# Expert result rows scattered by token from GpSimd, and the order of the last stage

## The edit

The rows in `xbuf` become 130 fp32 words wide: the 128 words of data lie between two words that hold the place of the token's result (a filler elsewhere). VectorE reads those places from each loaded pass (`destinations`). GpSimd scatters the result rows of a pass directly to `ytok`, in order of tokens, three per pass in between its low parts from the third pass on, the remaining ones after the last pass; seven output buffers instead of two. The store to `ybuf`, its zeroing and the gathers are gone; eight plain loads (`fetch`) read `ytok`. Rows are loaded into three buffers instead of two, and `load_up` stands ahead of `load_rows` in the queue. In the last stage the statistics, the power and the centre go block by block instead of in four rounds, `affine` and `gate` are apart, the gate is one SiLU on ScalarE, and blocks have three buffers instead of two. Weighing of blocks 0 and 1 moves behind the loop.

```diff
+            def fetch(n):
+                sp.dma_start(yg[:, n, :, :].rearrange("p k c -> p (k c)"),
+                             ytok[0:2 * B * T, :].rearrange("(p n r) c -> p n (r c)", p=P, n=TAUS)[:, n, :]).then_inc(s_gathered[n], 16)
...
             for c in range(LEAD - 1, NT):
                 i = c - LEAD
+                if 0 <= i < PASSES - 2:
+                    load_up(i + 2)
                 if -1 <= i < PASSES - 3:
                     load_rows(i + 3)
                 if 0 <= i < PASSES - 2:
-                    load_up(i + 2)
-                if 0 < i <= PASSES:
-                    store(i - 1)
-                if 0 <= i < PASSES - 2:
                     load_down(i + 2)
+            for i in range(RING):
+                sp.wait_ge(s_rows_out[i], 16 * BLK * len(range(i, PASSES, RING)))
+            for n in range(TAUS):
+                fetch(n)
...
-                    nc.gpsimd.indirect_dma_start(xbuf, bass.IndirectOffsetOnAxis(ap=slots[:, k, n:n + 1], axis=0), x16[:, n, :], None).then_inc(s_scattered, 16)
+                    nc.gpsimd.indirect_dma_start(xbuf, bass.IndirectOffsetOnAxis(ap=slots[:, k, n:n + 1], axis=0), x32[:, n, k:k + ROW - 1], None,
+                                                 element_offset=k).then_inc(s_scattered, 16)
...
+            def scatter(j):
+                i, k = j // BLK, j % BLK
+                if k == 0:
+                    pool.wait_ge(s_dest, i + 1)
+                    pool.wait_ge(s_y_copied, i + 1)
+                nc.gpsimd.indirect_dma_start(ytok, bass.IndirectOffsetOnAxis(ap=dest[:, i, k:k + 1], axis=0), ysb[:, i % RING, k, :], None,
+                                             bounds_check=2 * B * T - 1, oob_is_err=False).then_inc(s_rows_out[i % RING], 16)
...
+            sent_back = 0
             for i in range(PASSES):
-                low_parts(i)
-            pool.wait_ge(s_rows_out[0], 16 * ((PASSES + 1) // 2))
-            pool.wait_ge(s_rows_out[1], 16 * (PASSES // 2))
-            for n in range(6):
-                gather(n)
-            deviation(0)
-            gather(6)
-            deviation(1)
-            gather(7)
-            deviation(2)
-            deviation(3)
+                pool.wait_ge(s_keys, keys_steps(i + LEAD) + 4)
+                for f in range(FB):
+                    low_part(i, f)
+                    if i >= 2 and f < PER_STEP:
+                        scatter(sent_back)
+                        sent_back += 1
+            for j in range(sent_back, BLK * PASSES):
+                scatter(j)
+            for n in range(TAUS):
+                deviation(n)
...
+            for n in range(TAUS + 1):
+                if n:
+                    silu(n - 1)
+                if n < TAUS:
+                    normalise(n)
+                if n + BANKS < TAUS:
+                    weigh_rows(n + BANKS)
...
+            def destinations(i):
+                at = xin[i % LOADS]
+                dve.wait_ge(s_rows_in[i % LOADS], 16 * (i // LOADS + 1))
+                nc.vector.tensor_tensor(dest[:, i, :], at[:, :, 0], at[:, :, ROW - 1], ALU.min).then_inc(s_dest, 1)
...
+            def affine(n):
+                y = y2[n % DEEP]
+                dve.wait_ge(s_normed, B * (n + 1))
+                nc.vector.tensor_tensor(y, y, lnw_sb[:, :].unsqueeze(1).to_broadcast([P, B, C]), ALU.mult).then_inc(s_affine, 1)
+                dve.wait_ge(s_affine, 2 * n + 1)
+                nc.vector.tensor_tensor(y, y, lnb_sb[:, :].unsqueeze(1).to_broadcast([P, B, C]), ALU.add).then_inc(s_affine, 1)
+
             def gate(n):
...
+                r = res[n % DEEP]
+                dve.wait_ge(s_silu, n + 1)
+                after(dve, s_out[n % DEEP], 16 * (n // DEEP))
+                nc.vector.tensor_tensor(r, e2[n % DEEP], s1_all[:, B * n:B * n + B, :], ALU.mult).then_inc(s_gate, 1)
+                dve.wait_ge(s_gate, n + 1)
+                nc.vector.tensor_tensor(r, r, x_all[:, B * n:B * n + B, :], ALU.add).then_inc(s_result, 1)
...
+            for n in range(TAUS + 2):
+                if n < TAUS:
+                    spread(n)
+                if 1 <= n < TAUS + 1:
+                    affine(n - 1)
+                if n < TAUS:
+                    centre(n)
+                if n >= 2:
+                    gate(n - 2)
```

More of the change, by code:

```diff
@@ L9 @@
 BF16 = mybir.dt.bfloat16
+I32 = mybir.dt.int32
 ALU = mybir.AluOpType
@@ L45 @@
 BLK = SLOT // P
+ROW = C + 2
+RING = 7
+LOADS = 3
+PER_STEP = 3
 PASSES = (2 * B * T - E) // SLOT + E
@@ L54 @@
 BLOCKS = PASSES - 1 + E * E - 2 * B * T // SLOT + 1
-GATE = 4
-ROUNDS = [(0, 5), (5, 6), (6, 7), (7, 8)]
+DEEP = 3
 BANKS = 3
@@ L124, in carries @@
     return c - c // TAUS
-def round_of(n):
-    return sum(lo <= n for lo, _ in ROUNDS)
 def halves(ap):
@@ L148, in program @@
 def program(nc, x, proj_w, ffn_w, alpha, bias0, out_w, rope, eye, win_max, win_exp, pair_sel,
-            router_w, router_b, cheb_w, cheb_out_w, tri, descend, earlier, slot_tab, experts_w, b1, b2, ln_w, ln_b, out):
+            router_w, router_b, cheb_w, cheb_out_w, tri, descend, earlier, slot_tab, dest_ids, experts_w, b1, b2, ln_w, ln_b, out):
     ctx = ExitStack()
@@ L239, in program @@
         slots = sb("slots", [P, 2, NT], mybir.dt.int32)
-        x16 = sb("x16", [P, NT, 2 * C], F16)
-        zero_sb = sb("zero_sb", [P, 2 * C], F16)
+        x32 = sb("x32", [P, NT, ROW])
+        ids_sb = sb("ids_sb", [P, 2, NT])
+        dest = sb("dest", [P, PASSES, BLK], I32)
+        zero_sb = sb("zero_sb", [P, ROW])
         wb1 = sb("wb1", [P, 2, FB, 2, P], F16)
@@ L274, in program @@
         cheb = early1[:, :].rearrange("p (m j w) -> p j m w", m=5, j=ORD)
-        xin, xg16 = (xs[:, 2 * i:2 * i + 2, :, :, :].rearrange("p b h s d -> p (b h s d)") for i in range(2))
-        xin = xin.rearrange("p (i k c) -> p i k c", i=2, k=BLK)
+        xg16 = xs[:, 2:4, :, :, :].rearrange("p b h s d -> p (b h s d)")
+        rooms = [xs[:, 0:2, :, :, :].rearrange("p b h s d -> p (b h s d)").bitcast(F32),
+                 vd[:, :, :, :, :].rearrange("p a b i w -> p (a b i w)")[:, FB * B * P:],
+                 x32[:, :, :].rearrange("p t c -> p (t c)")[:, RING * BLK * C:]]
+        xin = [room[:, 0:BLK * ROW].rearrange("p (k c) -> p k c", k=BLK) for room in rooms]
         xg16 = xg16.rearrange("p (i s t) -> p i s t", i=2, s=2)
-        ysb = vd[:, :, :, :, :].rearrange("p a b i w -> p (a b i w)")[:, FB * B * P:FB * B * P + 2 * BLK * C].rearrange("p (i k c) -> p i k c", i=2, k=BLK)
+        ysb = x32[:, :, :].rearrange("p t c -> p (t c)")[:, 0:RING * BLK * C].rearrange("p (i k c) -> p i k c", i=RING, k=BLK)
+        x16 = x32[:, :, :].bitcast(F16)
         s1_all = xn1t_all
@@ L282, in program @@
                vd[:, :, :, :, :].rearrange("p a b i w -> p (a b i w)")[:, 0:FB * B * P]]
+        cwt = [hid[n // 4][0:E, (n % 4) * B * P:(n % 4 + 1) * B * P].rearrange("e (b c) -> e b c", b=B) for n in range(TAUS)]
         hid = [a.bitcast(F16).rearrange("p (s f t) -> p s f t", s=2, f=FB) for a in hid]
@@ L286, in program @@
         w16 = experts_sb[:, :, :].bitcast(F16).rearrange("p k (s c) -> p k s c", s=2)
-        res1, e3 = (gel[i].rearrange("p (b c) -> p b c", b=B) for i in range(2))
-        res, y2, e2 = [res0, res1], [y2, y3], [e2, e3]
+        res1, e3, y4, e4 = (gel[i].rearrange("p (b c) -> p b c", b=B) for i in range(4))
+        res4 = wb1[:, 0, :, :, :].rearrange("p f s c -> p (f s c)").bitcast(F32).rearrange("p (b c) -> p b c", b=B)
+        res, y2, e2 = [res0, res1, res4], [y2, y3, y4], [e2, e3, e4]
         yg = experts_sb[:, :, :].rearrange("p (n k b) c -> p n k (b c)", k=2, b=B)
@@ L293, in program @@
         a_ps = [t_ps[:, :, :], d_ps[1], d_ps[0]]
-        cwt = x16[0:E, :, :].rearrange("p t c -> p (t c)").bitcast(F32).rearrange("p (n b c) -> p n b c", b=B, c=P)
         o_ps = p_ps[:, 3 * C:4 * C]
@@ L297, in program @@
         count_ps = yq_ps[:, 0, 2 * P:4 * P]
-        xbuf = nc.dram_tensor("xbuf", (BLOCKS * SLOT, 2 * C), F16, kind="Internal").ap()
-        ybuf = nc.dram_tensor("ybuf", (BLOCKS * SLOT, C), F32, kind="Internal").ap()
-        s_out = [sem(f"s_out{i}") for i in range(2)]
+        xbuf = nc.dram_tensor("xbuf", (BLOCKS * SLOT, ROW), F32, kind="Internal").ap()
+        ytok = nc.dram_tensor("ytok", (2 * B * T + 1, C), F32, kind="Internal").ap()
+        s_out = [sem(f"s_out{i}") for i in range(DEEP)]
+        s_ids = sem("s_ids")
+        s_dest = sem("s_dest")
+        s_affine = sem("s_affine")
         s_late_weights = sem("s_late_weights")
@@ L306, in program @@
         s_zeroed = sem("s_zeroed")
-        s_y_zeroed = sem("s_y_zeroed")
         s_chosen = sem("s_chosen")
@@ L313, in program @@
         s_scattered = sem("s_scattered")
-        s_gathered = [[sem(f"s_gathered{n}_{k}") for k in range(2)] for n in range(TAUS)]
+        s_gathered = [sem(f"s_gathered{n}") for n in range(TAUS)]
         s_up_in = [sem(f"s_up_in{i}") for i in range(2)]
         s_down_in = [sem(f"s_down_in{i}") for i in range(2)]
```

(168 more changed lines are left out.)

## The program it belongs to

```python
xn = _layernorm(x, axis=-1)
s = _L1_attn_ref(xn, W_in, W_out)             # attention by Chebyshev polynomials, prefix sums
# the gate: 8 experts of 128 -> 512 -> 128, each token goes to 2 of them
topk_vals, topk_idx = jax.lax.top_k(flat @ router_w.T + router_b, 2)
topk_w = jax.nn.softmax(topk_vals, axis=-1)
for e in range(8):
    cw = jnp.sum(jnp.where(topk_idx == e, topk_w, 0.0), axis=-1)
    y = jax.nn.gelu(flat @ w1[e].T + b1[e], approximate=False) @ w2[e].T + b2[e]
    out = out + y * cw[:, None]
g = _silu(_layernorm(out + xn) * ln_w + ln_b)
x = x + s * g
```

## Baseline

| what | before |
|---|---|
| median of 3 runs | 735.24 us (735.2 to 735.3) |
| the profiled execution | 733.7 us |
| its span | 731.9 us |
| PE / DVE / ACT / POOL busy | 79% / 81% / 65% / 55% |
| mean granted clock of TensorE | 0.904 |

### One profiled run, no edit

One profiled execution on the slowest core, in us unless ns is written; L12 is line 12 of the kernel. 1 busy time (PEld: TensorE's weight loads), 2 busy tenths in 40 slices (PEclk: granted clock), 3 DMA queues, 4 the chain that ended last, 5 costly groups with the idle time before them and its releaser, 6 DMA issues.

```text
span 731.9 us, 21707 instructions
## 1 busy us (share of the span) xinstructions
PE 579.3 (79%) x7083; PEld 383.5 (52%) x7083; DVE 591.7 (81%) x1563; ACT 478.3 (65%) x1179; POOL 401.0 (55%) x625
## 2 busy tenths in 40 slices
PE   1799999978999799879435799999999998688421
PEld 0466666655666566556312466666666665354200
DVE  4688888897899789978549898888888888996396
ACT  0477667655777467566313899999999997345363
POOL 3224444443888558676771355555555553677882
PEclk9999999998999889999855899999999999679555
DMA  9999999960000000000012133333333331212141
GB/s 213 365 293 281 282 289 283 287 197 2 20 25 24 13 9 24 17 24 17 30 61 85 35 117 116 116 116 118 116 117 117 116 101 45 57 53 52 39 115 47
DMA packets 126495, 81.13 MB, mean 111 GB/s; under 512 B 10936, under 2 KB 117312, under 8 KB 126400
## 3 DMA queue, kind: packets, MB, share of 16 engines
q1 hardware_dynamic: 121264, 70.89, 32.4%
q0 software_dynamic: 5136, 9.02, 4.6%
HBM read 18.85 MB, written 49.55 MB: 93 GB/s over the span
## 4 chain that ended last, share of the span: by engine, by line
PE 26%; DVE 22%; ACT 18%; issue 18%; POOL 12%; DMA 1%; DVEq 1%; SPq 1%; ACTq 0%; POOLq 0%
POOL experts_sb L574 9%; PE m_ps L1098 4%; ACT rot L741 4%; DVE mneg L1212 3%; ACT pexp L743 3%; ACT vd L743 3%; PE p_ps L1052 3%; ACT vd L666 2%; PE e_ps L1110 2%; DVE rot L1256 2%; PE m_ps L874 2%; ACT early L719 2%; DVE early L1239 2%; PE e_ps L902 2%; PE m_ps L888 2%
## 5 line engine op out<-in xcount | busy, mean ns | idle before, releaser
L1212 DVE TENSOR_REDUCE mneg<-m_ps 128x4 bf16<-128x512 f32 x128 | 84.8, 684 | 18.7 <-PE m_ps L888 18.6
L625 ACT ACTIVATE pexp<-e_ps 128x512 f32<-128x512 f32 x128 | 73.2, 601 | 35.2 <-PE e_ps L921 32.8
L574 POOL DMA_INDIRECT experts_sb<-ybuf,slots x64 | 64.3, 1004 | 28.3 <-issue 19.0
L1098 PE MATMUL m_ps<-xs,wb 128*128 128x512 f16 x276 | 75.1, 382 | 3.7 <-ACT xs L751 3.7
L511 POOL DMA_INDIRECT xbuf<-x,slots x64 | 65.6, 1024 | 15.5 <-issue 11.6
L1061 PE MATMUL yq_ps<-kv,tri_sb 128*128 128x360 f32 x128 | 52.3, 538 | 9.6 <-DVE pr L1459 6.4
L519 POOL COPY xn_all<-early 128x128 f32<-128x128 f32 (+1 forms) x32 | 13.0, 406 | 74.1 <-DVE early L1222 69.9
L568 POOL TENSOR_TENSOR pexp<-rot,pexp 128x512 f16<-128x512 f32 x24 | 27.2, 1154 | 47.1 <-DVE kv L1434 45.6
L902 PE MATMUL e_ps<-early 128*128 128x256 bf16 x256 | 50.7, 278 | 2.7 <-DVE early L1299 2.0
L938 PE MATMUL yq_ps<-pexp,vd 128*32 128x128 f32 x512 | 50.8, 291 | 2.0 <-DVE pos L1356 0.9
L1460 DVE TENSOR_REDUCE yts<-pr 128x144 f32<-128x720 f32 x32 | 44.7, 1396 | 1.1
(11 more groups left out here) (221 smaller groups left out, 1952.5 us busy)
## 6 DMA issues: line engine op xcount, KB each, us to landing
xbuf<-zero_sb SPq DMA_DIRECT2D x71, 256.0 KB, 4.0
ybuf<-zero_sb SPq DMA_DIRECT2D x71, 256.0 KB, 3.7
wb<-experts_sb SPq DMA_DIRECT2D x46, 256.0 KB, 2.3
xs<-xbuf SPq DMA_DIRECT2D x23, 256.0 KB, 2.7
ybuf<-vd SPq DMA_DIRECT2D x23, 256.0 KB, 2.2
experts_sb<-in_experts_w SPq DMA_DIRECT2D x8, 512.0 KB, 6.7
x_all<-in_x SPq DMA_DIRECT2D x8, 256.0 KB, 5.5
xbuf<-x,slots POOLq DMA_INDIRECT x64, 2.4
```

Source lines behind the costliest of these rows:

```text
L574: nc.gpsimd.indirect_dma_start(yg[:, n, k, b * C:b * C + C], None, ybuf, bass.IndirectOffsetOnAxis(ap=slots[:, k, B * n + b:B * n + b + 1] ...
L625: nc.scalar.activation(pexp[:, j, :, :], e_ps[j % 2][:, :, :], ACT.Exp, scale=float(D) ** -0.5).then_inc(exp_ready.sem, 1)
L1098: last = nc.tensor.matmul(u_ps[f % 2], wb1[:, i % 2, f, a, :], xg16[:, i % 2, b, :], start=k == 0, stop=k == len(PARTS) - 1)
L1212: nc.vector.tensor_reduce(mneg[:, n.batch, j // 2, (j % 2) * NG:(j % 2) * NG + NG], m_ps[j % 2][:, :, :], AX.X, ALU.max, negate=True).then ...
```

## Timing with the edit

Run time went up by 1.5%.

The changed kernel takes 745.71 us (median, 743.45 to 747.55) against 735.27 us: ratio 1.015, 95% interval 1.0126 to 1.0173. It is slower by about 10.4 us, where 8 us less were forecast.

A forecast was written before the change was run, and what follows sets the result against it. The new end was to be a VectorE-paced pipeline of eight blocks: from near 670, 9 + 36 + 4.7 + 2.7 us gave a span of 722.3 against 731.9; 9.6 us gained, about 1.5 given back: 727 us, range 720 to 735.

The forecast's parts named there:

- It fits, barely: Expert loop on GpSimd: three scatters plus four low parts of about 1.16 us make 8.4 us, within the 9.09 us turn.
- The 23 small VectorE operations that read the rows' places, and the less even rows: Expert loop and scattered rows: these two costs were forecast to give back about 1.5 us of the gain.
- The strongest way to the other side: Expert loop: a scatter takes 1.4 us instead of 1.0, turn 9.75 us, 21 turns cost 14 us; slower given 0.12.
- The gathers leave the path: After the expert loop: scatters end near 650 us and eight plain loads return the rows before about 665, replacing 64 gathers.
- The last stage as a pipeline of blocks: Kernel's end: first VectorE block near 670 us, eight blocks at some 6 us each, ScalarE's 4.8 us hidden, span 722.3 us.

## Review

### Why the prediction was wrong

The forecast was 727 us with a range of 720 to 735; measured were 745.7 against 735.3. The main cause of the loss is that GpSimd's four low parts were pushed apart by the scatters between them and came to stand over short VectorE operations, which are held until GpSimd's operation ends: their bars end within 0.05 us of the low part's end, and one of 0.17 us became 1.19. That makes 2.2 us of holds in a turn of the expert loop, 1.24 us of which VectorE had to spare. The rest is what the turn grew by, from 9.09 to 10.06 us, in each of the 21 turns with scatters, and the loop by 20.5 us. Issuing the same scatters behind the second low part (one) and the fourth (two) instead, and changing nothing else, brought the turn back to 9.10 us and the kernel to 726.0 us against 734.6.

- **"It fits, barely"** is the step that failed: that three scatters fit beside four low parts in GpSimd's turn, so that the loop keeps its 9.09 us. The 8.4 us were right as a sum (8.2 us measured from the first low part to the end of the fourth) and the wrong question. The forecast counted each engine's own time in the turn and did not ask which VectorE operations would lie under the moved low parts. The trace of before had shown GpSimd waiting 2.34 us in each turn for VectorE's product of keys. So in the changed kernel the two form a circle: VectorE is held up to the end of the fourth low part, then needs 1.84 us up to that product, and only then the next four low parts begin, 8.22 + 1.84 = 10.06 us. With one scatter moved from behind the third low part to behind the fourth, GpSimd's stretch was 1.2 us shorter, but a hold of 2.14 us fell further ahead, and the turn was still 9.97 us.
- **The 23 small VectorE operations that read the rows' places, and the less even rows, 1.5 us together.** The operation on the places was 1.35 us long in the trace where it takes 0.15 us when free, yet without it in the loop the turn only went from 10.06 to 9.99 us, as the hold went to its neighbour (0.28 to 1.48 us), and the kernel took 743.5 us. The uneven rows of the first layer's scatters showed no cost on GpSimd: 1.03 us each, as before.
- **The strongest way to the other side, 739 us,** was a scatter of 1.4 us in the busy loop (by its own terms it is 741: 727 and 14). Scatters took 0.99 us; the loop did turn into the loss, but by another mechanism.
- **The gathers leave the path.** This was right, though the last scatter came at 676.5 us instead of near 650, with the longer loop: that is still 12 us before the last turn ends, and ScalarE begins to weigh right behind the last attention copy, with 0.0 us of waiting for rows where it had 14.8.
- **The last stage as a pipeline of blocks** was sized well. From the last attention output to the end, 57.9 us follow from the forecast (722.3 less 664.4), 55.7 us were measured, 67.5 us before. The block was 5.47 us instead of 6. The first one came 5.4 us behind the copy of the last rows instead of 3.5: its four sum matmuls took 3.8 us at a granted clock of 0.50 (690 to 696 us; the level of 1.2 GHz), after TensorE had been busy for 1.6 us of the 5 us ahead of it. In the kernel before, four such matmuls took 1.9 us at a granted clock of 1.00 (664 to 672 us).
- **The first layer** was taken as unchanged. It ended 3.6 us later in the changed kernel's profile. In the three variants of the changed kernel, with nearly the same first layer, it ended 3.3 us later than before (the scatters behind the second and the fourth low part), 0.3 earlier (no operation on the places in the loop) and 2.2 earlier (one scatter moved). So this part moves by several microseconds without a cause that the runs tell; it was not tried further.
- **That the reordered kernel reached 726.0 us,** beside the forecast of 727, does not make the forecast's terms right. In its profiled execution the last stage gained 11.9 us, where 9.6 were forecast, the loop lost 1.0, and the first layer ended 3.3 us later, which no term of the forecast holds.

The Trainium skill, "SBUF — State Buffer", section "Who interferes with whom", states that VectorE shares a port pair with GpSimd: an operation of VectorE that has two SBUF inputs, or that runs in a two-port mode as `tensor_scalar` can, and one of GpSimd that reads SBUF exclude each other for the whole instruction, and the one issued first wins. The traces agree on what is held: the two tiny operations, a `tensor_scalar` and a `tensor_tensor` from SBUF, ended 0.03 to 0.05 us behind a low part (1.19 instead of 0.17 us, 1.35 instead of 0.15), larger ones 0.15 us or so behind it (1.48 instead of 0.28 us), while a reduction that lay in part beside one kept its 1.4 us. On who wins, the bars look otherwise, and no run here shows at which moment an operation asked for the ports. The operation on the places began 0.14 us ahead of the low part that held it, and a denominators' operation that already waited behind one low part was held over the next one too.

### What to carry to other kernels

Before work is put between an engine's operations, draw both engines' turns in order of time, and ask what the shifted operations will lie over; a fitting sum of busy time says nothing on that. When a very short operation is suddenly a microsecond long, compare its end with the ends of the other engine's operations: if they agree, suspect a hold. Removing the held operation can just hand the hold to the next one, as it did here. The order of issue is then the cheapest thing to change: here it took the kernel from 1.015 to 0.988 of the time before.

### What the runs showed of the hardware

- A hold can span two GpSimd operations in a row: 2.31 us for a `tensor_scalar` on 16 elements in each partition that came just behind the start of two low parts (2.29 us together), with one scatter moved from behind the third low part to behind the fourth.
- A hold can begin before the GpSimd operation that causes it, inside the scatter ahead of it. In the changed kernel an output product that took 0.29 us elsewhere started 0.53 us into a scatter and ended only 0.15 us behind the low part that followed (three such turns in the trace, 1.82 us each):

```profile
625.76 1.82 DVE L1462 TENSOR_TENSOR yn<-yts,dn 128x128 f32<-128x128 f32 x1
```

```profile
625.23 0.99 POOL L584 DMA_INDIRECT ytok<-x,dest  x1 [0.17 <-issue]
626.25 1.18 POOL L576 TENSOR_TENSOR vd<-qt,vd 128x512 f16<-128x512 f32 x1
```

Started 0.2 us into a scatter, the same product was not held:

```profile
507.06 0.29 DVE L1462 TENSOR_TENSOR yn<-yts,dn 128x128 f32<-128x128 f32 x1
```

```profile
506.86 0.99 POOL L584 DMA_INDIRECT ytok<-x,dest  x1 [0.17 <-issue]
```

Where in the scatter the hold begins was not measured.
